# Attention transposes of one head at a time, 128x128, in a bank of their own, and modulation rows made during the first loads

### Which function is being tuned?

```python
# layer 0: differential attention, 8 heads of two 16-wide halves, causal
A1, A2 = Q1 @ K1.T * s, Q2 @ K2.T * s
attn = softmax(causal(A1)) - lam * softmax(causal(A2))
O = attn @ V;  O = O / rms(O) * rms_scale * (1 - 0.8);  out = O @ W_o
# layer 0: feed-forward that keeps one of 64 columns in each of 8 blocks
quant_mask = argmax(x @ m1 @ m2 + mb);  res = relu(mid[quant_mask]) @ w2[quant_mask] + b2
# layer 1: causal attention, 16 heads of 64, rotary
weights = softmax(causal(q @ k.T / 8));  out = (weights @ v) @ W_out
# layer 1: two layers of local attention (8 heads of 64, window 64, l2-normed q and k),
# each followed by a gated feed-forward
attn = softmax(windowed(bq @ bk.T));  x = x + (attn @ bv) @ wo
x = x + (a * gelu(g)) @ w2 + b2
```

### What does the change do?

Each head's probabilities are transposed in full 128x128 blocks into bank 3, first head 0, then (after ScalarE has copied that) head 1, which VectorE copies. The scores of head e always go to bank e, and the scores of the next cell wait for the exponentials instead of the copy. The product with the values goes to bank 2; the transposes that turn a group's result or inverses back go to bank 0, or 1 at the end. Each kind of work (scores, transposes, products, turning back, and their counterparts on the other engines) has its own list of planned times, and these lists are merged. The planned step of a wide cell is 4.8 instead of 4.6 us, of a window cell 6.2 instead of 7.2. In the layer-1 projections for the wide attention the values' products come after those of queries and keys, in banks 0 and 1. The other stages use other bank numbers, with fitting waits. The modulation rows, so far made at the second stream's start, 35 us into the plan, are made 1.5 us into it.

```diff
     def start(self, k):
         return self.pace.step * k
 
+    def turn(self, k, e):
+        return self.start(k) + self.pace.turned[e]
+
+    def evict(self, k, e):
+        return self.turn(k, e) + 0.65
+
+    def mix(self, k):
+        return self.turn(k, 1) + 1.5
+
     def keep(self, c):
-        return self.start(c + 1) + 1.65 if self.final(c) else self.start(c + 2)
+        return self.mix(c) + 0.7
 
     def back(self, c):
-        return self.keep(c) + 0.65 if self.late == 2 else self.start(c + 1) + 0.5
+        if self.final(c):
+            return self.mix(c) + (1.5 if self.per == 2 else 0.5)
+        return self.start(c) + self.pace.back
+
+    def back_bank(self, c):
+        return 1 if self.final(c) else 0
+
+    def copy(self, c):
+        return self.back(c) + 0.7
 
     def close(self, c):
-        return self.back(c) + 1.2 if self.final(c) else self.start(c + self.late) + self.pace.closed
+        return self.back(c) + (0.7 if self.per == 2 else 1.4)
 
 
 CAUSAL = [[(3, 0, 4 * P)], [(2, 0, 3 * P), (0, 3 * P, P)], [(1, 0, 2 * P)]]
 WINDOWS = [[(t, P * t, P) for t in range(NT)]]
-WIDE = Pace(4.6, (0.8, 1.45), 1.05, (1.6, 2.4), (2.65, 3.4), 3.8, 2.3, 3.45, 3.7)
-NARROW = Pace(7.2, (1.4, 2.1), 1.35, (2.2, 4.1), (4.2, 6.0), 6.4, 2.8, 5.95, 6.2)
-PAIR0 = Pairs(CAUSAL, HEADS, 2, 2 * DH0, 2, WIDE)
-PAIR1 = Pairs(CAUSAL, HEADS // 2, 1, DH1, 1, WIDE)
-LOCAL = Pairs(WINDOWS, HEADS // 2, 1, DHW, 1, NARROW)
+WIDE = Pace(4.8, (0.75, 1.4), (1.55, 2.35), (2.65, 4.15), 7.2)
+NARROW = Pace(6.2, (1.5, 2.2), (2.3, 4.2), (4.3, 6.15), 10.4)
+PAIR0 = Pairs(CAUSAL, HEADS, 2, 2 * DH0, WIDE)
+PAIR1 = Pairs(CAUSAL, HEADS // 2, 1, DH1, WIDE)
+LOCAL = Pairs(WINDOWS, HEADS // 2, 1, DHW, NARROW)
 ROUNDS = [PAIR0, PAIR1, PAIR1, LOCAL, LOCAL]
...
             if k >= 1:
-
-                pe.wait_ge(st.copied.sem, st.copied.at(k, r))
+                pe.wait_ge(st.exped.sem, st.exped.at(2 * k, r))
+            if A.last(k - 2):
+                pe.wait_ge(st.x_read.sem, st.x_read.at(A.group(k - 2) + 1, r))
             if A is LOCAL:
                 pe_window_scores(pe, st, pair, k)
                 return
...
-                    pe.matmul(st.bank((k + e) % 2)[:, at:at + n], st.q[half, to_q, qt * P:(qt + 1) * P], st.k[half, tile, 0:n], start=True, stop=False)
+                    pe.matmul(st.bank(e)[:, at:at + n], st.q[half, to_q, qt * P:(qt + 1) * P], st.k[half, tile, 0:n], start=True, stop=False)
...
         def pe_pair_turn(pe, st, A, r, k, e):
-            blocks = A.blocks(k)
-            if e == 0:
-                if k >= 1:
-                    pe.wait_ge(st.copied1.sem, st.copied1.at(k, r))
-                if A.last(k - A.late):
-                    pe.wait_ge(st.x_read.sem, st.x_read.at(A.group(k - A.late) + 1, r))
-            pe.wait_ge(st.exped.sem, st.exped.at(2 * k + e + 1, r))
-            for b, (_, at, _) in enumerate(blocks):
-                to = 64 * (len(blocks) * e + b)
-                for h in range(2):
-                    half, bank = slice(64 * h, 64 * h + 64), 2 if h else k % 2
-                    ins = pe.transpose(st.bank(bank)[:, to:to + 64], st.probs[half, 2 * (k % 2) + e, at:at + P], ident[half, half])
-                    if e and b == len(blocks) - 1:
-                        ins.then_inc(st.turned_p.sem, 1)
+            if e:
+                pe.wait_ge(st.copied.sem, st.copied.at(k + 1, r))
+            elif k:
+                pe.wait_ge(st.copied1.sem, st.copied1.at(k, r))
+            pe.wait_ge(st.exped.sem, st.exped.at(2 * k + 1 + e, r))
+            for b, (_, at, _) in enumerate(A.blocks(k)):
+                ins = pe.transpose(st.bank(3)[:, b * P:(b + 1) * P], st.probs[:, 2 * (k % 2) + e, at:at + P], ident[:, :])
+            ins.then_inc(st.turned_p.sem, 1)
 
         def pe_pair_back(pe, st, A, r, c):
             g = A.group(c)
@@ -512,10 +525,10 @@
                 pe.wait_ge(st.o_read.sem, st.o_read.at(g + 1, r))
             else:
                 pe.wait_ge(st.spread_done.sem, st.spread_done.at(g + 1, r))
-            pe.wait_ge(st.copied1.sem, st.copied1.at(min(c + A.late, len(A.cells)), r))
+            pe.wait_ge(st.exped.sem, st.exped.at(2 * c + (2 if A.final(c) else 3), r))
             src = st.kept if A is PAIR0 else st.spread
             for qt in range(NT):
-                ins = pe.transpose(st.bank(2)[:, qt * P:(qt + 1) * P], src[:, qt * P:(qt + 1) * P], ident[:, :])
+                ins = pe.transpose(st.bank(A.back_bank(c))[:, qt * P:(qt + 1) * P], src[:, qt * P:(qt + 1) * P], ident[:, :])
             ins.then_inc(st.turned_x.sem, 1)
 
         def pe_pair_mix(pe, st, A, r, k):
@@ -533,42 +546,45 @@
                 for t in range(NT):
                     for w in range(2):
                         for e in range(2):
-                            to, q = 64 * (NT * e + t), P * t + WIN * w
-                            ins = pe.matmul(st.bank(3)[64 * e:64 * e + 64, q:q + WIN], (st.v1 if w else st.v2)[:, t, 2 * pair + e, :],
-                                            st.turn[:, 2 * (k % 2) + w, to:to + WIN], start=True, stop=True)
+                            q = P * t + WIN * w
+                            ins = pe.matmul(st.bank(2)[64 * e:64 * e + 64, q:q + WIN], (st.v1 if w else st.v2)[:, t, 2 * pair + e, :],
+                                            st.turn[:, 2 * (k % 2) + e, q:q + WIN], start=True, stop=True)
                 ins.then_inc(st.mixed.sem, 1)
                 return
             blocks = A.blocks(k)
             for b, (qt, at, kt) in enumerate(blocks):
                 for e in range(2):
-                    to = 64 * (len(blocks) * e + b)
-                    part = st.turn[:, 2 * (k % 2):2 * (k % 2) + 2, to:to + 64]
+                    part = st.turn[:, 2 * (k % 2) + e, b * P:(b + 1) * P]
                     if A is PAIR0:
                         rows, v = 64 * e + 32 * (pair % 2), st.v0[:, kt, pair // 4 * 4 + 2 * e + pair // 2 % 2, :]
                     else:
                         rows, v = 64 * e, st.v1[:, kt, 2 * pair + e, :]
-                    ins = pe.matmul(st.bank(3)[rows:rows + A.out, qt * P:(qt + 1) * P], v, part, start=(kt == 0), stop=(kt == qt))
+                    ins = pe.matmul(st.bank(2)[rows:rows + A.out, qt * P:(qt + 1) * P], v, part, start=(kt == 0), stop=(kt == qt))
             ins.then_inc(st.mixed.sem, 1)
 
         def pe_pair_attention(pe, st, A, r, at):
-            pace = A.pace
-            for k in range(len(A.cells) + A.late):
-                if A.valid(k):
+            def scores():
+                for k in range(len(A.cells)):
                     yield at + A.start(k)
                     pe_pair_scores(pe, st, A, r, k)
-                if A.last(k - A.late) and not (A.late == 2 and A.final(k - A.late)):
-                    yield at + A.back(k - A.late)
-                    pe_pair_back(pe, st, A, r, k - A.late)
-                if A.valid(k - 1):
-                    yield at + A.start(k) + pace.mix
-                    pe_pair_mix(pe, st, A, r, k - 1)
-                if A.late == 2 and A.final(k - 1):
-                    yield at + A.back(k - 1)
-                    pe_pair_back(pe, st, A, r, k - 1)
-                if A.valid(k):
+
+            def turns():
+                for k in range(len(A.cells)):
                     for e in range(2):
-                        yield at + A.start(k) + pace.turned[e]
+                        yield at + A.turn(k, e)
                         pe_pair_turn(pe, st, A, r, k, e)
+
+            def mixes():
+                for k in range(len(A.cells)):
+                    yield at + A.mix(k)
+                    pe_pair_mix(pe, st, A, r, k)
+
+            def backs():
+                for c in A.ends():
+                    yield at + A.back(c)
+                    pe_pair_back(pe, st, A, r, c)
+
+            return merged(scores(), turns(), mixes(), backs())
 
         def pe_pair_out(pe, st, A, r, wo, bank, at):
...
                 if u == 1 and tail_of:
-                    pe.wait_ge(st.copied.sem, st.copied.at(len(tail_of.cells), r - 1))
+                    pe.wait_ge(st.x_read.sem, st.x_read.at(tail_of.groups, r - 1))
                 if u >= 2:
                     pe.wait_ge(st.prod.sem, st.prod.at(2 * u - 2, r))
                 pe.matmul(st.bank(u % 2), st.hT[:, u % NT * P:(u % NT + 1) * P], wq if u >= NT else wk, start=True, stop=True).then_inc(st.proj.sem, 1)
...
-        def pe_project_v(pe, st, r, wv, tail_of, T, at):
+        def v_bank(r, j):
+            return 2 if r >= 3 else j % 2
+
+        def pe_project_v(pe, st, r, wv, T, at):
             for j in range(NT):
                 yield at + T.v[j]
-                if j == 0 and tail_of:
-                    pe.wait_ge(st.x_read.sem, st.x_read.at(tail_of.groups, r - 1))
-                if j >= 1:
+                if r < 3 and j < 2:
+                    pe.wait_ge(st.prod.sem, st.prod.at(14 + 2 * j, r))
+                elif r < 3:
```

(142 more changed lines are left out.)

106 lines of the change are left out of this document (56 added, 50 removed).

### What does the profiler show before the change?

How to read it: one execution, slowest core, us unless ns; L and a number is a source line. 1 busy time by engine, 2 the same in 40 slices (tenths; PEclk the granted TensorE clock), 3 DMA queues, 4 the chain that set the end, 5 groups by cost and what they waited for, 6 DMA issues and landing times. The chain is left out here.

```text
span 827.3 us, 15896 instructions; the slowest of 8 cores (816.5 to 827.3 us)
## 1 busy us (share of the span) xinstructions
PE 650.5 (79%) x6260; PEld 424.7 (51%) x6260; DVE 487.3 (59%) x1105; ACT 383.3 (46%) x1116; POOL 167.7 (20%) x231
## 2 busy tenths in 40 slices
PE   1776888886769889899889878777768868877756
PEld 1453566665445555665655654544545535454543
DVE  2235566665796956555646677848733793863422
ACT  0332666663423335645736644446354434634421
POOL 0011111000105215015024002313210330321000
PEclk9896999998989989999999998958987977776766
DMA  8700000000000000000000000100100010010000
GB/s 239 245 1 1 1 2 2 2 2 1 1 1 0 1 2 1 2 1 2 2 1 1 2 2 1 45 1 2 45 2 1 1 44 2 2 45 1 14 2 13
DMA packets 6072, 15.20 MB, mean 18 GB/s; under 512 B 941, under 2 KB 3373, under 8 KB 5486
## 3 DMA queue, kind: packets, MB, share of 16 engines
q1 hardware_dynamic: 5998, 14.18, 6.0%
HBM read 9.99 MB, written 0.52 MB: 13 GB/s over the span
## 5 line engine op out<-in xcount | busy, mean ns | idle before, releaser
L801 ACT ACTIVATE s_probs<-ps,s_nm 128x128 f32<-128x128 f32 (+3 forms) x384 | 179.2, 477 | 100.3 <-DVE s_nm L1083 80.9
L1083 DVE TENSOR_REDUCE s_nm<-ps 128x1 f32<-128x384 f32 (+3 forms) x256 | 113.0, 483 | 81.5 <-PE ps L471 81.1
L505 PE MATMUL ps<-ident,s_probs 64*128 64x64 f32 x1536 | 95.2, 244 | 61.9 <-ACT s_probs L801 58.5
L505 PEld LDWEIGHTS ps<-ident,s_probs 64*128 64x128 f32 x1536 | 68.7, 146 | 117.6 <-issue 74.1
L467 PE MATMUL ps<-s_k,s_q 64*128 64x384 f32 (+3 forms) x512 | 105.8, 506 | 18.3 <-ACT s_turn L838 16.6
L1106 DVE COPY s_turn<-ps 128x512 f32<-128x512 f32 (+1 forms) x112 | 68.0, 608 | 57.8 <-PE ps L505 56.4
L550 PE MATMUL ps<-s_turn,s_v 128*32 128x128 f32 (+1 forms) x1280 | 92.0, 284 | 1.3 <-DVE s_turn L1106 1.1
L838 ACT COPY s_turn<-ps 128x512 f32<-128x512 f32 (+1 forms) x112 | 58.7, 525 | 68.5 <-PE ps L505 67.9
L801 ACT ACTIVATION_READ_ACCUMULATOR s_probs<-ps,s_nm 128x1 f32 x384 | 79.0, 206 | 0.0
L550 PEld LDWEIGHTS ps<-s_turn,s_v 128*32 128x32 f32 (+1 forms) x1280 | 67.3, 126 | 14.8 <-issue 9.9
L966 POOL TENSOR_TENSOR s_o<-s_turn 128x256 f32<-128x256 f32 x64 | 48.7, 783 | 84.2 <-DVE s_turn L1134 84.2
(11 more groups left out here) (163 smaller groups left out, 1007.8 us busy)
## 6 DMA issues: line engine op xcount, KB each, us to landing
s_o<-s_v SPq DMA_DIRECT2D x4, 512.0 KB, 4.4
w1qkv<-in_w1qkv_dram SPq DMA_DIRECT2D x1, 1536.0 KB, 10.9
wqkv<-in_wqkv_dram SPq DMA_DIRECT2D x1, 1536.0 KB, 14.1
s_o<-s_v SPq DMA_DIRECT2D x4, 384.0 KB, 5.7
s_o<-in_wmod_dram SPq DMA_DIRECT2D x2, 384.0 KB, 5.1
gw<-in_gw_dram SPq DMA_DIRECT2D x1, 682.0 KB, 17.0
s_k<-in_masks_dram SPq DMA_DIRECT2D x1, 544.0 KB, 7.1
s_x<-in_x_dram SPq DMA_DIRECT2D x2, 256.0 KB, 7.6
```

The lines of the kernel that those rows point to most:

```text
L505: ins = pe.transpose(st.bank(bank)[:, to:to + 64], st.probs[half, 2 * (k % 2) + e, at:at + P], ident[half, half])
L801: ins = act.activation(st.probs[:, 2 * (k % 2) + e, at:at + width], st.bank((k + e) % 2)[:, at:at + width], ACT.Exp, bias=st.nm[:, col:col ...
L1083: ins = dve.tensor_reduce(st.nm[:, col:col + 1], st.bank((k + e) % 2)[:, at:at + n], AX.X, ALU.max, negate=True)
```

### How long did it take before?

| | |
|---|---|
| median of 3 runs | 828.67 us (825.5 to 829.11) |
| the profiled execution's own time | 829.12 us |
| its span, slowest core | 827.3 us (cores: 816.5 to 827.3) |
| TensorE busy (granted clock 0.880) | 650.5 us, 79% |
| TensorE weight loads | 424.7 us, 51% |
| VectorE busy | 487.3 us, 59% |
| ScalarE busy | 383.3 us, 46% |
| GpSimd busy | 167.7 us, 20% |

### What was expected?

The kernel was taken to be mostly bound by TensorE, which carries both sequences in one fixed order. From 828.7 us, plus 15 for full-width transposes, minus 7 for the shorter cycle, minus 4 for modulation rows: 833 us, range 811 to 852 us.

### Faster or slower?

The kernel now needs 2.9% less time.

The changed kernel takes 804.14 us (median of 4 runs, 802.83 to 813.83) against 828.89 us for the kernel before in the same runs: a ratio of 0.9709, with a 95% interval of 0.9669 to 0.975. It is 24 to 25 us faster. The profiled execution took 803.74 us. In some executions the cores of one die, or of both, show a lower granted clock and take some per cent longer, whatever the kernel, so every ratio here leaves these executions out, and where too few others are left, single cores are compared.

The account below looks back on a forecast made before the run.

Parts of the forecast that it names:

- Full-width transposes cost TensorE 37 us: Attention transposes: 768 full 128x128 ones replace 1536 halves, adding 37 us of TensorE time, of which some 15 us show.
- A shorter cycle: Attention cells, mostly window attention: next scores wait only for exponentials, not ScalarE's copy; 7 us of gain.
- Modulation rows made during the first loads: 24 products and a handful of vector operations move to the first 30 us, when TensorE is little busy: 4 us gain.
- The strongest way to the other side: Idle time before transposes and scores, 103 us, shrinks, full clock holds longer: about 812 us; faster by over 0.5%: 0.38.

### Why was the prediction wrong?

The prediction was 833 us, slower, with a range of 811 to 852 us. The kernel takes 804.14 us, faster by 2.9% (ratio 0.9709, 0.9669 to 0.975), below the range.

**The main cause**, which no term of the sum held: the change sorts the work of the two sequences in another order in the two window layers. Every engine runs one list, merged by planned times. The change shortened the planned step of a window cell (one pair of heads) from 7.2 to 6.2 us and lengthened the planned lag of the second sequence behind the first from 35 to 36 us (this line is not in the diff above), and with that the second sequence's window attention falls elsewhere against the first one's gated feed-forward. Before, TensorE's list had transposes between the feed-forward's two sets of products, and they waited 3.33 us for exponentials behind the GELUs; from one cell to the next it took 17.7 us, now 10.3 us. From the first window output product to the end it took 227.4 us and takes 201.7 us, 25.7 us less, which is the whole gain. Three runs, each of which altered planned times alone, show that it is the order. The change with the planned step of a window cell back at 7.2 us needs 228.0 us for this part; with what follows the window attention planned 3.5 us later it needs 222.0 us. The kernel before with the new window attention alone (its full-width transposes, banks, waits and planned times) needs 222.1 us at a lag of 35 us and 202.7 us at 36 us, where the operations of four engines stand in exactly the order of the change. In that last run four cores took 791.6 to 793.9 us over the whole, as the change's do (792.4 to 801.9 us), so the rest of the change brought nothing that shows at the end.

**Full-width transposes cost TensorE 37 us, of which 15 us were to show.** The first half was right: put alone into the kernel before, they took 33 us more (94.9 to 128.1 us on core 4). The second half was wrong: the time did not move (ratio 1.0014, 0.9989 to 1.004). The cost showed in layer 0 (the first layer-1 projection started 10.1 us later), and most of it came back in the window layers. The sum charged TensorE's time as if its speed were fixed. On core 4 of the kernel before the granted clock is 0.83 between 600 and 700 us and 0.80 between 700 and 800, so TensorE spends much time at 1.2 GHz, and with the wider transposes it spent less: 119 us at the lower level instead of 166 us (medians of the cores). The Trainium skill, page "TensorE: Matmul & The Clock Gate", section "Part 1: The HAM clock gate (the 'warmup' mystery)", says that TensorE is throttled by default and that activity releases it; the fall from 166 to 119 us agrees. The same page, section "Part 4: PE-mode transpose", says of a transpose in PE mode that the full clock does not engage for it, as it does not count as busy in the same way; here, where each transpose is a product with an identity in float32, making the transposes wider, and nothing else, brought the clock up, and the measurement decides. Whether the added columns or the longer busy time did it is not shown.

**A shorter cycle, mostly in the window attention, worth 7 us, because scores no longer wait for a copy.** The place was right, the reason was not. With the banks and waits of the change, and only the planned step back at 7.2 us, nothing is gained over the kernel before (ratio 1.0029, 1.0001 to 1.0056). The wait that was read (28.0 us on weight loads, 16.6 us on products) is that of the wide attention's scores. The window scores, among which the gain was looked for, waited far less for a copy, 7.2 us on weight loads and 3.4 us on products; the row of the kernel before is this (L482 begins a window cell's scores, L838 is ScalarE's copy; in us, times, longest):

```profile
PEld ps L482 <- ACT s_turn L838: 7.2, 9, 1.2
```

When these waits went, the wait for exponentials stayed: with the step at 7.2 us the transposes wait 22 us for them from the first window output product on, where it was 20 us before. And in the wide attention, whose scores lost 28.0 us of such waits, nothing was gained: its last output product group starts 5.3 us later than before.

**Modulation rows made during the first loads, worth 4 us.** Not settled. The first layer-1 projection starts at 251.7 us in both kernels. With full-width transposes alone it started at 261.8 us, so in layer 0 something gives 10 us back: the early rows, the separate banks, the new plan, or several of them.

**The strongest way to the other side** was said to be that waits shrink because each has its own bank and place in the order, the clock stays up and the extra columns only fill idle time, for 812 us. It named 103 us of idle time, but that adds 28.0 us of weight loads and 16.6 us of products that wait for the same copies, and in the trace the 16.6 us lie wholly within the 28.0. Waits did shrink: transposes wait 29.4 us for exponentials instead of 58.5. But nearly all of it, 25.6 of 28.9 us on core 4, falls before the last wide output product group, in stages that end 5.3 us later and not earlier, and with the planned step of a window cell back at 7.2 us, where nothing is gained, the wait is down to 39.5 us as well. The clock did rise (0.926 to 0.941 instead of 0.880 to 0.902). From the first window output product on, TensorE is busy for 151.2 instead of 164.1 us and idle for 50.6 instead of 63.4 us (median of cores 4 to 7). The idle time goes with the order: the microsecond of lag alone takes it from 66.0 to 50.1 us. Of the 12.9 us of busy time, 8.0 were already gained by the new window attention at a lag of 35 us (156.1 us), so the higher clock does not come from the order alone.

The failed step in one sentence: the sum was made from durations and waits of the parts that the diff rewrites and had no term for the changed planning numbers, when these reorder all engines' lists and were worth 26 us; beside that, the 15 us charged for full width were 0 over the whole span.

### What carries over to other kernels?

Where two independent streams share in-order engines, the order is a resource of its own: a microsecond in the lag between them was worth 19 us here, while 33 us of added TensorE work changed nothing at the end. Look for places where one stream's short serial chain (GELU with its table loads, norm) crosses the other's wait, and read which instruction in the list stands ahead of ready work. A wait that goes is not yet time gained: here 29 us less of waiting for exponentials lay mostly where the end did not move. And before TensorE's added time is charged, look at its granted clock stage by stage: here full width cost 10 us in layer 0, and gave some 7 us back in the window layers, where the clock was 0.80 to 0.83.

### What was not expected of the hardware?

- 33 us of added time in transposes changed the time by 0.14% (interval from -0.11% to +0.4%), as time at 1.2 GHz fell by 47 us (166 to 119 us).
- A change of ScalarE between exponentials and GELU costs 1.28 us in the trace: the last exponential's read-out ended at 610.85 us, the table load took 1.28 us, the GELU began at 612.14 us. The Trainium skill, page "ScalarE: Activation LUTs", section "What ACT_TABLE_LOAD costs", gives 1283 ns for the load and about 1380 ns for a drain, 2.66 us together; here the load agrees, and no drain is seen before or behind it. The loads are eight in both kernels, so they are not what changed; what changed is what stood behind them.
